# Moving scores, the first exponential and half of a normalisation in an eight-batch graph and convolution layer

## What was changed

The sixth split chunk is 5 in place of 6, which makes the split chunks one run of 0 to 5. TensorE forms the scores of chunks 2, 3 and 4 inside gates r, z and n, where they came after them. ScalarE takes exponentials 2 to 5 one place earlier, and exponential 0 of the next batch ahead of the normalisation; VectorE normalises the first four pieces and ScalarE the last four. On VectorE the last part of the convolution's sum (`y_outer`) is written into the end of a batch, masks 2 to 4 move behind the low parts, and the low part of chunk 5 lies ahead of the differences and the statistics.

```diff
@@ -46,9 +46,8 @@
 WARM_UP = 22
 ABUF = 3
 KEEP_WARM = 10
-SPLIT = (0, 1, 2, 3, 4, 6)
+SPLIT = (0, 1, 2, 3, 4, 5)
 NS = len(SPLIT)
-RUN = NS - 1
 
 
 W_C1 = 0
@@ -227,7 +226,7 @@
         def split_chunks(t):
 
             chunks = t.rearrange("p (c d) -> p c d", c=NC)
-            return ((slice(0, RUN), chunks[:, 0:RUN, :]), (slice(RUN, NS), chunks[:, SPLIT[RUN]:SPLIT[RUN] + 1, :]))
+            return ((slice(0, NS), chunks[:, 0:NS, :]),)
 
         z_last = ab[:].rearrange("p r u -> p (r u)")
         half = [slice(h * N // 2, (h + 1) * N // 2) for h in range(2)]
@@ -404,7 +403,7 @@
                         pe.wait_ge(n_lo_set, b)
                 if c in SPLIT and not first:
                     k = SPLIT.index(c)
-                    pe.wait_ge(msg_lo_set, 2 * b)
+                    pe.wait_ge(msg_lo_set, b)
                     pe.wait_ge(a_hi_set, NS * (b - 1) + k + 1)
                     for n, (w, a) in enumerate(((msg_hi[p], a_hi), (msg_lo[p], a_hi), (msg_hi[p], a_lo))):
                         if n == 2:
@@ -528,6 +527,7 @@
             def gate_rz(g, p, j, ready):
                 three(banks(ps_m), W_HH + j * P, W_HH + (j + 1) * P, banks(x_hi[p]), banks(x_lo[p]),
                       True, False)
+                scores(g + 1, j + 2)
                 if j == 0:
                     pe.wait_ge(n_lo_set, g + 1)
                 three(banks(ps_m), W_IHN + j * P, W_IHN + (j + 1) * P, banks(n_hi), banks(n_lo),
@@ -548,6 +548,7 @@
             def gate_in(g):
                 pe.wait_ge(z_act, g + 1)
                 three(banks(ps_m), W_IHC + 2 * P, W_IHC + 3 * P, banks(c_hi), banks(c_lo), True, False)
+                scores(g + 1, 4)
                 three(banks(ps_m), W_IHN + 2 * P, W_IHN + 3 * P, banks(n_hi), banks(n_lo),
                       False, True).then_inc(in_ready, 1)
 
@@ -589,6 +590,8 @@
                         else:
                             pe.wait_ge(pre_n_set, b)
                         conv1(b + 1, 1 - p)
+                    if c == 4 and not first:
+                        scores(b, c + 1)
                     if c == 4 and last:
                         pe.wait_ge(pre_n_set, b)
                         three(banks(ps_m), W_HH + 2 * P, W_HH + 3 * P, banks(x_hi[p]), banks(x_lo[p]),
@@ -606,8 +609,6 @@
                         pe.wait_ge(exp_done, (b + 1) * NC)
                         score_operands(b + 1)
                     conv2(b, p, mid, n1, first)
-                    if c + 1 in EARLY and not first:
-                        scores(b, c + 1)
                     if c > 0:
                         sum_messages(b, p, c - 1, first)
                 if first:
@@ -823,12 +824,15 @@
 
             def batch(b, p, first, last):
                 for c in range(NC):
-                    exps(b, c, first)
+                    if first or c in (1, 6, 7):
+                        exps(b, c, first)
                     if c == NC - 1 and last:
                         c_high(b, True)
                         c_full(b)
                     if c in (1, 2, 3) and not first:
                         a_high(b, c - 1)
+                    if c in (1, 2, 3) and not first:
+                        exps(b, c + 1, False)
                     if c == 1 and not first:
                         he_high(b, True)
                         h3_high(b, True)
@@ -856,10 +862,9 @@
                         msg_parts_high(1 - p)
                     if c == 6 and not last:
                         ee_high(b + 1, True)
-                    if c == 6 and not first:
+                    if c == 5 and not first:
+                        a_high(b, c - 1)
                         a_high(b, c)
-                    if c == 5 and not first:
-                        a_high(b, 4)
                     if c == 7 and not last:
                         both_operands(b + 1)
                     if c == 7 and first:
@@ -887,8 +892,9 @@
                         w_sum_high(2)
                     if c == 4 and first:
                         w_sum_high(3)
+                    if c == 7 and not last:
+                        exps(b + 1, 0, False)
                     if c == 7 and not first and not last:
-                        norm_apply(b - 1, 0)
                         norm_apply(b - 1, 1)
 
             x_high(0, 0, False)
@@ -939,7 +945,7 @@
 
             def msg_low(n, p):
                 dve.wait_ge(msg_set, n + 1)
-                dve.wait_ge(msg_hi_set, 2 * n)
+                dve.wait_ge(msg_hi_set, n)
                 for k, chunks in split_chunks(msg[p][:]):
                     dve.tensor_tensor(msg_lo[p][:, k, :], chunks, msg_hi[p][:, k, :].bitcast(F32),
                                       ALU.subtract).then_inc(msg_lo_set, 1)
@@ -1197,6 +1203,8 @@
                 if c == 7:
                     y_inner(b, p)
                 mask(b, c)
+                if c == 7:
+                    y_outer(b, p)
                 if c == 0:
                     negative_corners_low()
                     tap_16_low()
...
@@ -1271,28 +1282,30 @@
                     if last:
                         last_batch(b, p, c)
                         continue
-                    if c == 0:
-                        y_outer(b - 1, 1 - p)
+                    if c == 2:
+                        reset_n(b - 1)
                     if c == 3:
+                        blend_x(b - 1)
                         x_low(dve, b + 1, 1 - p)
                     if c == 7:
                         y_inner(b, p)
-                    mask(b, c)
+                    if c not in (2, 3, 4):
+                        mask(b, c)
                     if c in (1, 2, 3):
                         a_low(b, c - 1)
+                    if c in (1, 2):
+                        mask(b, c + 1)
                     if c == 0:
                         msg_low(b, p)
                         c_low(b - 1)
                         n_low(b - 1)
-                    if c == 2:
-                        reset_n(b - 1)
-                        blend_x(b - 1)
                     if c == 5:
                         a_low(b, 4)
                         messages_and_s(b + 1, True, True)
                     if c == 3:
                         pre_n(b - 1)
                         y_corners(b, p, 0, False)
+                        mask(b, c + 1)
                     if c == 4:
                         blend_n(b - 1)
                         a_low(b, c - 1)
@@ -1304,13 +1317,15 @@
                     if c == 5:
                         score_rows(b + 1)
                         y_mid(b, p)
+                        a_low(b, c)
                         dve.wait_ge(he_lo_set, b + 1)
                         both_differences(dve, b + 1)
                     if c == 6:
                         norm_measure(b - 1, (0, NC))
                         norm_variance(b - 1, (0, NC))
-                    if c == 6:
-                        a_low(b, c)
+                    if c == 7:
+                        y_outer(b, p)
+                        norm_apply(b - 1, 0)
 
 
             dve.memset(h_f[:, :, 0:PAD4], 0.0)
```

More of the change, by code:

```diff
@@ L1239, in last_batch @@
                     y_outer(b, p)
-                mask(b, c)
+                if c == 2:
+                    reset_n(b - 1)
+                if c == 3:
+                    blend_x(b - 1)
+                if c not in (2, 3, 4):
+                    mask(b, c)
                 if c == 6:
@@ L1244, in last_batch @@
                     a_low(b, c - 1)
-                if c == 6:
+                if c in (1, 2):
+                    mask(b, c + 1)
+                if c == 5:
                     a_low(b, c)
```

## What the kernel has to compute

```python
h = relu(bn(conv1d(xc, conv1_w, 0)))               # 128 -> 128, one tap
x_conv = relu(bn(conv1d(h, conv2_w, 8)) + xc)      # 17 taps
s = x @ w_se.T + b_se                              # 3 coordinates a node
A = exp(-(sq_n + sq_m - 2 * s @ s.T)) * mask       # 1024 x 1024
x_nmp = A @ relu(x @ w_msg.T + b_msg)
gi = concat(x_conv, x_nmp) @ w_ih.T + b_ih         # r, z, n parts
gh = x @ w_hh.T + b_hh
r = sigmoid(gi_r + gh_r); z = sigmoid(gi_z + gh_z)
n = tanh(gi_n + r * gh_n)
out = layernorm(x + (1 - z) * n + z * x)
```

## The kernel as it stood

| | |
|---|---|
| median of 3 runs | 410.99 us (410.92 to 411.44) |
| profiled execution, its own time | 410.76 us |
| its span | 408.9 us |
| TensorE (PE) busy | 390.2 us, 95% |
| VectorE (DVE) busy | 330.7 us, 81% |
| ScalarE (ACT) busy | 259.6 us, 63% |
| GpSimd (POOL) busy | 82.0 us, 20% |

### Profiler output for the unedited kernel

The page is one execution under the profiler, slowest core; times in us unless marked ns, Lnnn a source line. Parts: engine busy times, 40 slices in busy tenths (PEclk is TensorE's granted clock), DMA queues, the critical chain, the costliest instruction groups (busy, mean ns, idle before and its releaser), DMA issues.

```text
span 408.9 us, 6473 instructions
## 1 busy us (share of the span) xinstructions
PE 390.2 (95%) x2202; PEld 326.2 (80%) x2202; DVE 330.7 (81%) x569; ACT 259.6 (63%) x335; POOL 82.0 (20%) x68
## 2 busy tenths in 40 slices
PE   8999999999899989999899998999989998999991
PEld 8777778887789868898688977888878986889681
DVE  6999866997679975899649976699767997577875
ACT  3872685657845795647956578565884579553552
POOL 1000521014300333006130062002430042300102
PEclk9999999999999999999999999999999999999997
DMA  7734351324522254121722137122452225311011
GB/s 231 288 132 134 128 201 54 103 78 131 207 71 97 92 178 168 65 103 51 256 103 103 51 112 247 51 103 87 124 200 89 90 78 168 143 53 51 2 51 51
DMA packets 21823, 48.25 MB, mean 118 GB/s; under 512 B 2352, under 2 KB 11440, under 8 KB 21680
## 3 DMA queue, kind: packets, MB, share of 16 engines
q1 hardware_dynamic: 21808, 48.06, 34.7%
HBM read 43.85 MB, written 4.19 MB: 117 GB/s over the span
## 4 chain that ended last, share of the span: by engine, by line
PE 46%; DVE 23%; issue 12%; ACT 11%; POOL 5%; DMA 1%; ACTq 0%; SPq 0%; DVEq 0%; POOLq 0%
PE ps_m L385 21%; PE ps_c L443 10%; PE ps_n L413 6%; DVE a_f L932 5%; POOL rstd L1437 4%; PE ps_n L417 4%; ACT gates L820 4%; PE ps_s L397 3%; DVE stats L1099 3%; ACT c_hi L782 2%; DVE gates L1083 2%; DVE ab L1017 2%; ACT gates L795 2%; ACT a_f L696 2%; DVE d_f L187 1%
## 5 line engine op out<-in xcount | busy, mean ns | idle before, releaser
L932 DVE TENSOR_TENSOR a_f<-a_f,adj_ring 128x1024 f32<-128x1024 f32 x64 | 79.2, 1237 | 47.7 <-ACT a_f L696 47.7
L696 ACT ACTIVATE a_f<-ps_s 128x1024 f32<-128x1024 f32 x64 | 65.9, 1030 | 65.6 <-PE ps_s L397 65.5
L443 PE MATMUL ps_c<-d_hi,w_hi 128*128 128x256 f32 x320 | 88.1, 283 | 0.3 <-ACT d_hi L725 0.3
L443 PE MATMUL ps_c<-d_hi,w_lo 128*128 128x256 f32 x320 | 88.1, 283 | 0.0
L443 PE MATMUL ps_c<-d_lo,w_hi 128*128 128x256 f32 x320 | 88.1, 283 | 0.0
L443 PEld LDWEIGHTS ps_c<-d_hi,w_hi 128*128 128x128 f32 x320 | 59.2, 189 | 3.1 <-ACT d_hi L725 0.7
L443 PEld LDWEIGHTS ps_c<-d_lo,w_hi 128*128 128x128 f32 x320 | 59.4, 189 | 2.5
L443 PEld LDWEIGHTS ps_c<-d_hi,w_lo 128*128 128x128 f32 x320 | 59.4, 189 | 1.0
L193 POOL TENSOR_TENSOR d_lo<-d_f,d_hi 128x1040 fp32r<-128x1040 f32 x7 | 18.1, 2586 | 200.4 <-ACT d_hi L725 200.4
L937 DVE TENSOR_TENSOR a_lo<-a_f,a_hi 128x1024 fp32r<-128x1024 f32 x42 | 51.2, 1218 | 0.1
L705 ACT CAST a_hi<-a_f 128x1024 fp32r<-128x1024 f32 x42 | 44.0, 1047 | 4.4 <-PE ps_n L413 2.3
(11 more groups left out here) (227 smaller groups left out, 763.6 us busy)
## 6 DMA issues: line engine op xcount, KB each, us to landing
adj_ring<-adjT_in SPq DMA_DIRECT2D x64, 512.0 KB, 3.3
x_f<-xT_in SPq DMA_DIRECT2D x8, 512.0 KB, 3.8
x_gate<-xT_in SPq DMA_DIRECT2D x8, 512.0 KB, 4.6
out<-gates SPq DMA_DIRECT2D x32, 128.0 KB, 2.1
gates<-w_c_in SPq DMA_DIRECT2D x1, 1024.0 KB, 5.8
msg<-w_hh_in SPq DMA_DIRECT2D x1, 192.0 KB, 6.7
msg<-w_ih_in SPq DMA_DIRECT2D x1, 192.0 KB, 6.6
x_gate<-w_ih_in SPq DMA_DIRECT2D x1, 192.0 KB, 6.7
```

Of the source, the lines that this page charges most:

```text
L443: return pe.matmul(ps_c[:, at:at + T], w_at(w_lo if s == 2 else w_hi, k, t), (d_lo if s == 1 else d_hi)[:, d, t:t + T], start=begins, stop ...
L696: act.activation(a_f[c % ABUF][:], ps_s[:], ACT.Exp, scale=-1.0).then_inc(exp_done, 1)
L932: dve.tensor_tensor(a_f[c % ABUF][:], a_f[c % ABUF][:], adj_ring[:, c % SLOTS, :], ALU.mult).then_inc(masked, 1)
```

## Timing with the edit

Faster: a run takes 1.6% less time than it did.

The changed kernel took 404.04 us (median of 4 runs, 403.71 to 405.09) against 410.96 us for the kernel before: a ratio of 0.9835, 95% interval 0.9814 to 0.9856. The profiled execution has a span of 402.1 us, 6.8 less than before.

What follows compares the result with a forecast made beforehand. The prediction took TensorE as the limit in batches 2 to 7, busy 390.2 of 408.9 us. Winning 1.0 to 1.2 us in six batches, 6 to 7 us, with nothing counted for the scores, gave 404.4 us, range 402.8 to 407.6.

Steps and rivals of the forecast that it cites:

- the gain must come from this one wait: Gate r, batches 2 to 7: TensorE's wait for ScalarE's hn activation, 7.2 us in six pieces, is the whole gain.
- ScalarE would start the copies behind the normalisation 1.0 us sooner: End of a batch: ScalarE starts the next copies at 244.75 in place of 245.77; TensorE loses 1.0 to 1.2 us less.
- the shift, GpSimd's result for which the normalisation waits, would come 1.1 us later: End of a batch: chunk 5's low part (1.22 us) ahead of the statistics on VectorE brings the shift near 243.2.
- only the 1.2 us shown as a wait could be won: Gate r, six batches: TensorE gets back 1.0 to 1.2 of its 1.2 us wait, 6 to 7 us in all.
- the earlier scores and the split would cost nothing and perhaps give 0.1 us a batch: Inside the gates: scores only change places, inputs being there; counted as nothing, perhaps 0.1 us a batch for fewer late restarts.

## Review

### Why the prediction was right, and what it missed

**The main cause.** The time fell because ScalarE's hn activation, for which gate r on TensorE waits in six of the eight batches, comes sooner. From the start of the last plain sum of a batch (the messages of its last chunk, which is not split) to the first matmul of gate r it was between 6.81 and 7.10 us before and is 5.38 us now, 9.0 us less in six batches. That activation is sooner mainly because VectorE takes four of the eight normalisation pieces off ScalarE: in the kernel before, with that alone moved, the time fell from 410.75 to 402.84 us. With only the end of a batch changed (exponential first, four of eight normalisation pieces on VectorE) the stretch took the same 5.38 us and the kernel 401.66 us, 9.1 under the 410.75 us of the kernel before, measured beside it. With the whole change but for that, it took 414.21 us and TensorE again waited six times 1.2 us.

**That the gain must come from this one wait, 7.2 us in six pieces of 1.2.** Right as to the place. TensorE's busy time is 390.2 us before and 390.9 after, its work did not change, and of the waits that come back in every batch this was the only one, and it vanished. It was not right as to the most that could be won there (see below).

**That ScalarE would start the copies behind the normalisation 1.0 us sooner, and 1.0 to 1.2 us a batch would be won.** The chain was right, the size too low. Measured from the last plain sum, the hn activation started 5.65 us after it before (248.96 less 243.31) and 4.22 us after it in the changed kernel (243.99 less 239.77): 1.4 us sooner. The first copy came 1.4 us sooner as well, 1.06 us behind the start of that sum (240.83) in place of 2.46 (245.77).

**That the shift, GpSimd's result for which the normalisation waits, would come 1.1 us later.** This step missed: it came 0.3 us later. It was there 1.24 us ahead of the last sum before (242.07 against 243.31) and 0.90 us ahead in the changed kernel (238.87 against 239.77). The low part of chunk 5 (1.22 us) did move ahead of the statistics, but GpSimd's power, the instruction in front of the shift, also became shorter: its next instruction started 2.62 us after it before and in the kernel with the end of a batch alone (233.77 to 236.39), and 1.72 us after it in the changed kernel (236.56 to 238.28). Next to the long ones VectorE ran a subtraction with both inputs in SBUF (233.60, 1.22 us), next to the short ones an operation that reads one input from PSUM. The Trainium skill, "SBUF — State Buffer", section "Who interferes with whom", says that a VectorE instruction with two SBUF inputs contends with a GpSimd instruction that reads SBUF; the trace agrees, at 0.9 us a time. For the kernel's time it mattered little: the shift was there at 238.87, before ScalarE had ended the exponential, and the kernels with the long power (401.66 and 402.65 us) were no slower than those with the short one (402.87 and 404.04 us). No run changed the power's length alone.

**That only the 1.2 us shown as a wait could be won.** Too low. Each batch had a second wait that no row shows as idle TensorE: the hn matmuls, which write the `ps_m` that the normalisation reads, stood until ScalarE had ended all eight pieces (242.11 + 2.90 = 245.01, first hn matmul 245.16), while the plain sum ahead of them, 1.88 us by its rows, still counted as busy. With the end of a batch alone the hn matmuls came 1.37 us after the start of that sum in place of 1.85. Not all of that was lost, for two matmuls that follow a plain sum at once are slow: the first hn pair held the next one off for 0.81 us (239.80 to 240.61) where it came early and for 0.54 us (245.16 to 245.70) where it came late. The convolution products behind the hn matmuls start 3.11 us behind the sum in place of 3.32, and over the six batches 18.73 us in place of 20.36. So the hidden wait is 1.6 of the 9.1 us, and nearly all the rest is the visible wait of 7.2 us. The Trainium skill, "Perfetto Trace Analysis", section "Identifying the Most-Contended Engine", says that matmul busy time is no good measure of the distance to the limit since matmuls are pipelined; the trace agrees, for in one batch (194.76 to 243.31) TensorE is busy 47.29 of 48.55 us in the kernel before, and for the same work 46.99 of 46.99 us (191.44 to 238.43) with the end of a batch alone.

**That the earlier scores and the split would cost nothing and perhaps give 0.1 us a batch.** This step missed the other way. With only the split added to the end of a batch the kernel took 402.87 us, with only the order of scores, exponentials and masks added 402.65 us, with both 404.04 us, where the end of a batch alone took 401.66. Both together give back 2.4 us. In the traces the six batches take 282.8 us with the end of a batch alone, 283.0 with the split, 283.4 with the order and 284.3 with both.

Of these 1.5 us, 0.9 us is a wait of TensorE too short for the list, 0.07 to 0.36 us a batch: the transposes that form the next score operands wait for chunk 7's exponential (end 234.18, transposes 234.24). That exponential is late because ScalarE waited 1.28 us for VectorE's differences. The split puts the low part of chunk 5 (1.22 us) ahead of them, and the order lets VectorE start on the product of gate n 0.5 us later (22.95 in place of 22.44 us behind the last sum), since TensorE now forms the scores of chunk 4 inside that gate. Another 0.5 us comes with the order, in steps too small to be given to an instruction. The hn matmuls also waited for VectorE's four pieces, which came 0.3 to 0.4 us later against TensorE, but gate r followed after the same 5.38 us. Outside the batches the split costs 0.34 us behind the last of them. The remainder, 0.6 us in the profiled executions, was not separated from the variation of start and last store. These costs are read from the traces; no run took one of them out alone.

So the forecast of 404.4 us stood near 404.04 us because two errors cancelled: the gain of the main cause was put at 6 to 7 us and is 9.1, and the rest of the change, put at nothing, costs 2.4.

**What each half of the cause is worth.** With all eight pieces on ScalarE behind the exponential the kernel took 411.92 us; with four on VectorE and the exponential still behind ScalarE's four, and no other change, 402.84 us. The half on VectorE carries 7.9 us and the new order of the exponential 1.2, the size of the latter being uncertain, as the intervals of the two times overlap. With all eight pieces on ScalarE and the rest of the change in place, the exponential ahead is worth 2.3 us (414.21 less 411.92). Putting it ahead in the kernel before, with nothing else changed, was not tried.

### What to carry to other kernels

When a saturated TensorE shows one wait that comes back in each batch, follow its releaser's engine back to the last point where that engine itself waited, and take out of that chain what another engine can do in a gap it already has: here four pieces of 0.4 us on VectorE, which had 2.6 to 2.7 us idle at that point in each of the six batches. Measure such a stretch from start to start between two fixed matmuls; the idle time of TensorE hid 1.6 of 9.1 us here, and the list of waits a further 0.9 us in pieces of 0.1 to 0.4. And when a change has several parts, time each with the part that is known to gain: here the rest of the change cost 2.4 of the 9.1 us, and two parts that lengthened the batches by 0.1 and 0.6 us alone lengthened them by 1.5 us together.

### What the runs showed of the hardware that was not expected

- GpSimd's power on 128x8 elements took 2.54 us beside a VectorE subtraction with two SBUF inputs and 1.64 us beside one that reads PSUM, and all six batches of a kernel show the same one of the two: the mean of a kernel's nine such instructions is 2.10 us in the former kernels and 1.50 us in the latter.
- A VectorE subtraction of 128x1024 and a GpSimd subtraction of 128x520, each with two SBUF inputs, took 2.23 and 2.29 us where they met, in the changed kernel, and 1.22 and 1.29 us apart, with the split alone added to the end of a batch:

```profile
204.27 2.29 POOL L216 TENSOR_TENSOR d_lo<-e_f,d_hi 128x520 fp32r<-128x520 f32 x1
205.41 2.23 DVE L943 TENSOR_TENSOR a_lo<-a_f,a_hi 128x1024 fp32r<-128x1024 f32 x1
```

```profile
202.36 1.29 POOL L216 TENSOR_TENSOR d_lo<-e_f,d_hi 128x520 fp32r<-128x520 f32 x1
204.98 1.22 DVE L937 TENSOR_TENSOR a_lo<-a_f,a_hi 128x1024 fp32r<-128x1024 f32 x1
```

  Here both paid, whereas beside the power only GpSimd did (VectorE's subtraction kept its 1.22 us). The loss falls into time in which VectorE would wait: it is idle for 1.85 and 1.23 us at its next two waits (210.81 and 215.54).
- The two matmuls right after a plain 32-bit sum are slow to follow each other: the score pair after one is shown with 1.02 or 1.03 us (236.61 in the kernel with the split), against 0.62 or 0.63 us elsewhere, and the next group starts 0.86 us behind it in place of 0.46.
